# Adding the first residual in the out projection's banks, moving the FFN weights onto other buffers, and reordering the work behind the value products

## What was changed

- VectorE no longer forms `base`. A quarter of the out projection gets h added in its PSUM bank, is multiplied by the gate there, and is added to x into `xres`: three operations of a quarter in place of two.
- `xt` (x) and `hbuf` (h) have buffers of their own and are kept to the end. W1 and W2 lie over the operands of the even pairs, as does the high part of the hidden layer; their transfers wait for the first scores of the last step. The split halves of W1 lie over `Pt`.
- The casts of the weights (`cast_w`) wait for GpSimd's last sum, and the third `gelu` for the last split of the weights.
- In the last step the first column sums stand at slot 20 in place of 21.
- The lists behind the value products have another order.

```diff
-    dve_item("base", 0) + dve_item("normalise") + [(21, "column", 0), (22, "inverse", 0)] + dve_item("base", 1) + \
+    dve_item("normalise") + [(20, "column", 0), (22, "inverse", 0)] + \
     [(23, "out", 0), (None, "norm", 0), (31, "turn", 0), (None, "spread", 0)]
...
-TAIL_PE = [("out part", 0), ("lora", 0), ("lora", 1), ("out part", 1), ("column", 1), ("ffn1", 0), ("inverse", 1), ("turn", 1),
-           ("lora", 2), ("lora", 3), ("out", 2), ("ffn1", 1), ("turn", 2), ("ffn2", 0), ("out", 3), ("ffn1", 2),
-           ("turn", 3), ("ffn2", 1), ("ffn1", 3), ("ffn2", 2), ("ffn2", 3), ("ffn2", 4)]
-TAIL_M = [("lora", 0), ("lora", 1), ("out", 1), ("column", 1), ("inverse", 1), ("lora", 2), ("lora", 3), ("out", 2),
-          ("ffn2", 0), ("out", 3)] + [("ffn2", n) for n in range(1, 5)]
-TAIL_DVE = [("h3_low", 0), ("lora", 0), ("lora", 1), ("w_low", 0), ("out", 1), ("statistics", 1), ("column", 1), ("w_low", 1),
-            ("shift", 1), ("inverse", 1), ("lora", 2), ("lora", 3), ("h3_low", 1), ("w_low", 2), ("w_low", 3), ("out", 2),
-            ("statistics", 2), ("hidden", 0), ("shift", 2), ("hidden", 1), ("hidden", 2), ("hidden", 3), ("h3_low", 2),
-            ("ffn2", 0), ("out", 3), ("statistics", 3), ("shift", 3), ("hidden", 4), ("hidden", 5), ("h3_low", 3),
-            ("ffn2", 1), ("hidden", 6), ("hidden", 7), ("ffn2", 2), ("ffn2", 3), ("ffn2", 4)]
-TAIL_ACT = [("w_high", 0), ("w_high", 1), ("gelu", 0), ("norm", 1), ("gelu", 1), ("turn", 1), ("w_high", 2), ("w_high", 3),
-            ("gelu", 2), ("norm", 2), ("gelu", 3), ("turn", 2), ("gelu", 4), ("norm", 3), ("gelu", 5), ("turn", 3),
+TAIL_PE = [("out", 1), ("column", 1), ("lora", 0), ("lora", 1), ("inverse", 1), ("lora", 2), ("out", 2), ("lora", 3),
+           ("turn", 1), ("ffn1", 0), ("out", 3), ("turn", 2), ("ffn1", 1), ("ffn2", 0), ("turn", 3), ("ffn1", 2),
+           ("ffn2", 1), ("ffn1", 3), ("ffn2", 2), ("ffn2", 3), ("ffn2", 4)]
+TAIL_M = [("out", 1), ("column", 1), ("lora", 0), ("lora", 1), ("inverse", 1), ("lora", 2), ("out", 2), ("lora", 3),
+          ("out", 3)] + [("ffn2", n) for n in range(5)]
+TAIL_DVE = [("h3_low", 0), ("out", 1), ("column", 1), ("lora", 0), ("lora", 1), ("inverse", 1), ("statistics", 1), ("w_low", 0),
+            ("shift", 1), ("w_low", 1), ("lora", 2), ("h3_low", 1), ("w_low", 2), ("out", 2), ("statistics", 2),
+            ("lora", 3), ("shift", 2), ("hidden", 0), ("w_low", 3), ("hidden", 1), ("h3_low", 2), ("out", 3),
+            ("statistics", 3), ("shift", 3), ("hidden", 2), ("hidden", 3), ("ffn2", 0), ("h3_low", 3),
+            ("hidden", 4), ("hidden", 5), ("ffn2", 1), ("hidden", 6), ("hidden", 7), ("ffn2", 2), ("ffn2", 3), ("ffn2", 4)]
+TAIL_ACT = [("w_high", 0), ("w_high", 1), ("norm", 1), ("turn", 1), ("w_high", 2), ("gelu", 0), ("w_high", 3), ("gelu", 1),
+            ("norm", 2), ("turn", 2), ("norm", 3), ("gelu", 2), ("gelu", 3), ("turn", 3), ("gelu", 4), ("gelu", 5),
             ("gelu", 6), ("gelu", 7)]
...
-        xt, hbuf, w1_sb, w2_sb = shared(
-            [("xt", [P, NT, D], f32), ("hbuf", [P, NT, D], f32)],
-            [("w1_sb", [P, KD, HID], f32), ("w2_sb", [P, NH, D], f32)])
+        xt, hbuf = sb("xt", [P, NT, D]), sb("hbuf", [P, NT, D])
...
-        w1_h, w1_l, *even_pair = shared([(n, [P, KD, HID], f32r) for n in ("w1_h", "w1_l")], operands(0))
+        w1_sb, w2_sb, hid_h, *even_pair = shared([("w1_sb", [P, KD, HID], f32), ("w2_sb", [P, NH, D], f32)],
+                                                 [("hid_h", [P, 2, NH, QT], f32r)], operands(0))
...
-        wd, silu_bc, ws, ws_h, ws_l, hid_h, Pt = shared(
+        wd, silu_bc, ws, ws_h, ws_l, w1_h, w1_l, Pt = shared(
...
-            [("hid_h", [P, 2, NH, QT], f32r)], [("Pt", [P, P_RING, HALF], f32)])
+            [(n, [P, KD, HID], f32r) for n in ("w1_h", "w1_l")], [("Pt", [P, P_RING, HALF], f32)])
...
                 if p == NP - 1:
-                    sp.wait_ge(base_done, NHALF)
+                    sp.wait_ge(t_ready, T_AT["score", p, 0] + 1)
                     for n in W_PIECES:
                         load_w(n)
...
             def cast_w(n):
+                act.wait_ge(add_done, ADDS * NP)
...
             def gelu(n):
                 q = n // 2
+                if n == 2:
+                    act.wait_ge(w_split, 4)
...
             def first_residual(q):
...
+                dve.tensor_tensor(rows, rows, hbuf[:, TPQ * q:TPQ * (q + 1), :], ALU.add).then_inc(x1_done, 1)
+                dve.wait_ge(x1_done, 2 * q + 1)
                 dve.tensor_tensor(rows, rows, row(2, TPQ), ALU.mult).then_inc(x1_done, 1)
-                dve.wait_ge(x1_done, q + 1)
-                dve.wait_ge(base_done, NHALF)
-                dve.tensor_tensor(sl, rows, sl, ALU.add).then_inc(m_used, 1)
+                dve.wait_ge(x1_done, 2 * q + 2)
+                dve.tensor_tensor(sl, rows, xt[:, TPQ * q:TPQ * (q + 1), :], ALU.add).then_inc(m_used, 1)
...
-            def base(half):
-
-                tiles = slice(TPH * half, TPH * (half + 1))
-                dve.tensor_tensor(xres[:, tiles, :], hbuf[:, tiles, :], row(2, TPH), ALU.mult).then_inc(gated_h, 1)
-                dve.wait_ge(gated_h, half + 1)
-                dve.tensor_tensor(xres[:, tiles, :], xres[:, tiles, :], xt[:, tiles, :], ALU.add).then_inc(base_done, 1)
```

More of the change, by code:

```diff
@@ L348, in build @@
             sem(n) for n in ("normed_x", "centred", "modulated", "shifted", "normed_h", "normed"))
-        gates_done, gated_h, base_done = sem("gates_done"), sem("gated_h"), sem("base_done")
+        gates_done = sem("gates_done")
         c_high, swap_split, pair_split, wv_split = (sem(n) for n in ("c_high", "swap_split", "pair_split", "wv_split"))
@@ L1400, in _ @@
                         guard_gates()
-                    elif what == "base":
-                        base(n)
                     elif what == "max2":
```

## The computation

```
x = L0_attn_x                                  # 8 x 1024 x 256, one batch on each core
h = layernorm(x) * (1 + ca) + sa
attn(h): softmax(q k / 8) v, 16 heads of 64    # q, k rotated
x1 = x + ga * (attn(h) @ w_out.T + h)          # ga: the guarded gate; the residual inside is h
h3 = layernorm(x1) * (1 + cb) + sb
even, odd = rows of tokens 1..16 of h3
W1' = W1 + scale * even[:4] x odd[:4]          # 1024 x 256
W2' = W2 + scale * even[4:] x odd[4:]          # 256 x 1024
out = x1 + gb * (gelu(h3 @ W1'.T + b1) @ W2'.T + b2)
```

## Where the time went without the edit

| | |
|---|---|
| median of 3 runs | 501.59 us (486.06 to 516.0) |
| the profiled execution | 486.01 us |
| its span, slowest core (core 4) | 484.1 us |
| spans of the 8 cores | 480.0 to 484.1 us |
| TensorE (PE) busy | 462.2 us, 95% |
| GpSimd (POOL) busy | 332.0 us, 69% |
| VectorE (DVE) busy | 352.8 us, 73% |
| ScalarE (ACT) busy | 226.3 us, 47% |

### Its profile

One profiled execution on the slowest core, in us unless ns is written; L12 is line 12 of the kernel. 1 busy time (PEld: TensorE's weight loads), 2 busy tenths in 40 slices (PEclk: granted clock), 3 DMA queues, 4 the chain that ended last, 5 costly groups with the idle time before them and its releaser, 6 DMA issues.

```text
span 484.1 us, 7805 instructions; the slowest of 8 cores (480.0 to 484.1 us)
## 1 busy us (share of the span) xinstructions
PE 462.2 (95%) x2816; PEld 281.3 (58%) x2816; DVE 352.8 (73%) x532; ACT 226.3 (47%) x446; POOL 332.0 (69%) x271
## 2 busy tenths in 40 slices
PE   6989999899999999999999999999999798999997
PEld 6756544544545445455454545545453474989997
DVE  2776878778888789788888878978659835676442
ACT  1353454544465544645436454464454223755560
POOL 1252358579889989989998998988999919202100
PEclk9999999999999999999999999999999799999999
DMA  6700020001200010120120001011012050000001
GB/s 187 232 1 1 26 84 2 1 1 46 56 2 39 15 48 0 46 56 2 45 56 1 29 21 43 0 46 44 3 62 71 1 173 2 0 2 15 8 23 45
DMA packets 13318, 18.59 MB, mean 38 GB/s; under 512 B 5728, under 2 KB 9312, under 8 KB 13024
## 3 DMA queue, kind: packets, MB, share of 16 engines
q1 hardware_dynamic: 12976, 18.02, 12.3%
q10 hardware_dynamic: 304, 0.07, 0.1%
HBM read 12.66 MB, written 1.11 MB: 28 GB/s over the span
## 4 chain that ended last, share of the span: by engine, by line
PE 75%; DVE 16%; issue 4%; DMA 3%; ACT 2%; POOL 0%; SPq 0%; DVEq 0%; ACTq 0%
PE O L782 19%; PE T L737 15%; PE M L548 8%; PE T L750 5%; DVE mxp L1206 5%; PE R L502 4%; PE T L622 4%; PE M L596 3%; PE T L531 3%; PE M L622 2%; PE R L622 2%; PE R L596 2%; DMA VS<-in_w_mod 2%; PE T L563 1%; DVE VS L1222 1%
## 5 line engine op out<-in xcount | busy, mean ns | idle before, releaser
L1082 POOL TENSOR_TENSOR acc<-acc,Pt 128x512 f32<-128x512 f32 x192 | 251.8, 1332 | 25.5 <-ACT Pt L942 14.3
L942 ACT ACTIVATE Pt<-T 128x512 f32<-128x512 f32 x256 | 135.7, 605 | 155.8 <-PE T L750 155.7
L1206 DVE TENSOR_REDUCE mxp<-M 128x2 f32<-128x1024 f32 x120 | 147.0, 1225 | 53.5 <-PE M L548 50.0
L782 PE MATMUL O<-Pt,Vp 128*64 128x512 f32 x512 | 126.7, 613 | 0.0
L782 PEld LDWEIGHTS O<-Pt,Vp 128*64 128x64 f32 x512 | 31.1, 137 | 61.1 <-issue 38.6
L548 PE MATMUL M<-k_high,q_high 64*128 64x512 f32 x250 | 58.8, 452 | 6.1 <-DVE mxp L1206 5.5
L548 PEld LDWEIGHTS M<-k_high,q_high 64*128 64x128 f32 x250 | 24.4, 183 | 63.2 <-DVE mxp L1206 32.7
L1082 POOL TENSOR_TENSOR acc<-Pt 128x512 f32<-128x512 f32 x32 | 42.5, 1350 | 15.4 <-ACT Pt L942 15.4
L1012 POOL TENSOR_TENSOR rstd<-ve,neg_half 128x4 f32<-128x4 f32 (+1 forms) x8 | 8.2, 1031 | 64.8 <-DVE ve L1120 64.8
L737 PE MATMUL T<-q_high,k_high 64*128 64x512 f32 x256 | 51.8, 399 | 0.7 <-ACT Pt L942 0.6
L737 PE MATMUL T<-q_high,k_low 64*128 64x512 f32 x256 | 50.8, 391 | 0.0
(11 more groups left out here) (202 smaller groups left out, 704.7 us busy)
## 6 DMA issues: line engine op xcount, KB each, us to landing
Vp<-VS SPq DMA_DIRECT2D x8, 512.0 KB, 3.0
rb<-inverse_sums SPq DMA_DIRECT2D x14, 256.0 KB, 3.8
w_sb<-in_w SPq DMA_DIRECT2D x8, 256.0 KB, 6.4
xt<-in_x SPq DMA_DIRECT2D x2, 512.0 KB, 9.8
wp<-in_w_pair SPq DMA_DIRECT2D x8, 128.0 KB, 3.8
cos_sin<-in_rope SPq DMA_DIRECT2D x1, 1024.0 KB, 10.4
VS<-in_w_mod SPq DMA_DIRECT2D x1, 1024.0 KB, 13.8
wo<-in_w_out SPq DMA_DIRECT2D x1, 1024.0 KB, 5.2
```

What stands on the lines that cost most here:

```text
L782: mm = pe.matmul(OB[DH * h:DH * h + DH, :], Vp[u][:, k, DH * h:DH * h + DH], Pt[:, (2 * i + h) % P_RING, :], start=(k == 0), stop=(k == NT ...
L942: act.activation(Pt[:, j % P_RING, :], bank[:, :], ACT.Exp, scale=SCALE).then_inc(t_used, 1)
L1082: added = pool.tensor_tensor(sl, Pt[:, (j - 2 + h) % P_RING, :] if k == 1 else sl, Pt[:, (j + h) % P_RING, :], ALU.add)
L1206: dve.tensor_reduce(mxp[:, part, at:NT:TPH, m % 2], MM[:, :, :], AX.X, ALU.max).then_inc(m_used, 2)
```

## A guess before measuring

TensorE, 95% busy, was taken as the bound, so only its holes and slow stretches could be won. 5.3 us won in the last step less about 1 us in the tail: about 4 us, 486.0 to 482 us, range 478 to 487.5.

## Measured

The kernel now needs 0.6% less time.

The changed kernel's profiled execution took 482.25 us, where that of the kernel before took 486.01 us. The ratio of the times is 0.994, with a 95% interval of 0.9922 to 0.9958: 2 to 4 us less.

The account below looks back on a forecast made before the run.

Parts of the forecast that it names:

- 5.3 us won in the last step: Last pair's step: the 2.7 us wait goes, plus 1.0 on inverse rows, 1.4 on value products, 0.2 on the projection.
- about 1 us lost behind it: Tail, behind the last step: net loss about 1 us from added VectorE additions and new waits, less one wait that goes.
- the whole clock loss: Behind the hole, granted clock 0.50 until about 386.3: drop goes, winning 1.0 us inverse rows, 1.4 value products, 0.2 projection.
- a faster first projection quarter: Projection behind the last step's value products: about 0.2 us won as the clock drop goes.
- the other terms of the forecast, 5.1: Last step: 2.7 us for the reciprocals' wait, about 1.0 us on inverse rows, 1.4 us on value products.
- about 1 us ahead of the third projection quarter: Tail: a wait that the new list brings before the third projection quarter, about 1 us.
- about 2 us ahead of the third transposition: Tail: new list's wait of about 2 us, since norm 2 stands behind the last cast and a gelu.
- the 1.26 us wait for the spread tokens: Tail: the wait for D_sb in the kernel before, 1.26 us, forecast to go.
- the third residual operation: Tail, VectorE: one more addition of 0.7 us for each quarter of the projection.
- What was foreseen to cost nothing: Tail: casts gated by GpSimd's adds, ending at 410.1 before; these move earlier, so no wait expected there.

## Afterwards

### Why the direction was right, and where the sum went wrong

The prediction was 482 us, 4 us less of span than before: 5.3 us won in the last step, about 1 us lost behind it. The profiled execution took 482.25 us and the ratio of the times is 0.994 (0.9922 to 0.9958), some 3 us less. Two stretches of each core tell why. The step, from the end of the last row maxima of the last pair to the first matmul of the first out projection quarter, fell from 20.0 to 15.3 us; the tail, from there to TensorE's last matmul, grew from 94.3 to 96.35 us. So 4.7 us were won and 2.1 us lost, both as means over eight cores, and 2.65 us are left.

**That 482 was met to 0.25 us is in part luck.** The gain was forecast 0.6 us too large and the loss some 1 us too small. The profiled executions differ by 3.76 us all the same, since the slowest core of the kernel before left the part ahead of the step 2.1 us later than that of the changed kernel (366.65 against 364.56 us), while the means of the eight cores agree there to 0.2 us, so this is scatter from core to core and not the change. Two other executions of the changed kernel took 483.14 and 483.57 us.

**The main cause of the gain is that VectorE no longer does the base ahead of the normalisation.** Before, the first half of the base took VectorE from 374.64 to 379.08 us, and TensorE stood still for 2.73 us, waiting for the column reciprocals, with the clock at its lower level (granted clock 0.50) behind the hole. The prediction said this and priced it at 5.3 us. Put back as dead work in the changed kernel (computed and not used), the base brought back the wait (2.36 to 3.87 us) and the lower clock on all eight cores, and the step went from 15.3 to 20.4 us. Moved behind the inverse multiplication in the kernel before, with all else as it was, it gave nearly all of the gain without any other part of the change: 20.0 to 15.8 us, at a ratio of 0.9911 (0.9876 to 0.9945). So neither the earlier column sums, nor the new buffers, nor the earlier transfers of the weights are needed for it. On cores without a clock loss 0.3 us are left to the rest of the change (15.4 against 15.1); there TensorE still waits 0.39 us for the reciprocals, so the column sums' earlier slot is the likely source, which no run shows alone.

**A part of that term was over-sized: the lower clock doesn't go with the hole alone.** The prediction let the whole clock loss go with the wait. In the changed kernel's profile core 4 still had a granted clock of 0.56 and 0.59 in the two windows behind the column sums, with TensorE busy throughout, and lost 1.6 us by it against the other seven cores, or 0.2 us of the mean. Another 0.2 us of the 5.3 were a faster first projection quarter, and there was nothing to win there: it took 7.17 us on core 4 before and after. Between the profiled core of before (20.1 us) and a core of the changed kernel at full clock (15.1 us) lie 5.0 us, close to the other terms of the forecast, 5.1.

**The step that failed is the price of the tail.** The prediction put "about 1 us" there. It had named both waits that came: about 1 us ahead of the third projection quarter (1.07 measured) and about 2 us ahead of the third transposition (1.88 measured, 0.19 before), less the 1.26 us wait for the spread tokens that went. Its own terms sum to 1.7 us, and the tail lost 1.8 us on six cores. So the sum was short by its own numbers. On the other two cores the clock fell behind the second column sums and the loss was 2.7 and 2.8 us.

**The larger part of that loss was put on no path.** The prediction laid the 2 us ahead of the third transposition to the order on ScalarE: the third norm stands behind the last cast and a gelu. It gave the third residual operation (the addition of h in the bank, on VectorE) 0.7 us a quarter, and put it on no path. The runs say that this operation is the larger part. In the table the old lists are those of the kernel before and the new ones those of the change; all four kernels have the new buffers and waits:

| tail stretch, us | residual in two operations | in three |
|---|---|---|
| old lists | 94.3 | 96.0 |
| new lists | 94.8 | 96.1 |

(cores whose granted clock stayed at 1.00 in the tail; the left column also forms the base, behind the inverse multiplication, where it cost the tail nothing in the kernel before). The third operation costs 1.7 us with the old lists and 1.3 with the new ones; the new lists cost 0.5 us with two operations, and 0.2 with three. The operation stands on VectorE ahead of the statistics of a quarter, which gate the norm, which gates the transposition that TensorE waits for. The order is the other part: with two operations and the new lists 1.15 of the 1.88 us of the third transposition's wait stay. With three operations and the third norm moved ahead of the gelu, the wait of 1.88 us went, but a wait of 0.73 us for ScalarE's next transposition came in its place, and only 0.9 us were won.

**What was foreseen to cost nothing cost nothing.** The casts now wait for GpSimd's last sums, and the weights lie in other buffers. With two-operation residuals, the old lists and these new places and waits, the tail is 94.3 us, that of the kernel before, on all six cores whose clock was not lowered. In the changed kernel GpSimd's sums were over at 405.8 us on core 4, 0.2 us ahead of the column sums that need them; the margin is thin, and with the third norm moved ahead these column sums waited 0.16 us for them on core 4.

So the change as a whole removed work that only stood in the wrong place, and paid for it with work on a path that is tight. The move alone leaves a sum of both stretches of 110.1 us; the whole change has 111.65, and the kernel before 114.3. The times, with ratios of 0.9911 and 0.994 whose intervals overlap, don't part the first two.

### What to carry to other kernels

Before work is removed from an engine, see what it only stands ahead of: here one reordering on VectorE gave 4.2 of the 4.7 us, because the same work fits under a projection that occupies TensorE for 7 us. An added operation that looks cheap (0.7 us a quarter, on an engine busy for 72% of the span) is priced by the chains that it stands in: here it cost 1.3 to 1.7 us, by way of the chain from a projection quarter through statistics and norm to the next transposition. And when new waits are named, their sum is written down from their own numbers. Where cores begin a stage at different times, measure from an event of that stage on every core: differences of 0.5 us were plain in the stretches that the times did not show.

### What the hardware showed that was not expected

The granted clock fell to its lower level without a hole in TensorE's work. Where the base stood ahead of the normalisation, with waits of 2.36 to 4.03 us, it fell on all 16 cores of two profiles, on two of them already ahead of the wait. In the six profiles in which the base does not stand there, it fell on 20 of 46 cores (two that ran at 0.81 later are left out), at the end of the 16 column sums, each of which moves one column (`128x1`), or up to 1.2 us behind them. The rest kept 1.00 in the same work, and the price was 1.6 to 1.7 us. In five of these profiles TensorE had no wait there; in the sixth, the kernel before with the base moved, it waited 0.39 us, and two of eight cores fell. On these two cores the DMA engines were all but idle then (a share of 0.04 or less), so the earlier transfers of the weights are not needed for the fall. In the changed kernel it also fell on two of eight cores behind the second column sums (0.50 from 408 to 410 us on core 1). What decides between cores can't be told from these traces. The Trainium skill, "TensorE: Matmul & The Clock Gate", section "What's actually happening", says that the clock is set by how busy TensorE has been lately, by a monitor that runs free and does not start with the kernel. That part of the cores falls and part does not, in one program, agrees with the second point; that no run here moved the column sums against the monitor leaves it unproved. The profile's busy time doesn't show the first point: on core 4 of the changed kernel TensorE counts as busy for 2.00 of 2.00 us in each window in which the clock was lower.

An addition on VectorE of two operands in SBUF takes nearly twice the time if it begins beside GpSimd's sums. The addition of the base, 128x1024, took 2.17 us while GpSimd summed and 1.23 us behind the end of these sums (at 382.4 us on core 4), in the run that moved the base. Over all cores of the five profiles with a base, the 52 that began during the sums took 2.17 to 2.19 us, also where the sums ended halfway through, and the 28 that began behind them 1.22 or 1.23 us. Its multiplication by the gate took 1.21 us behind the sums and anything from 1.22 to 2.35 us beside them. The Trainium skill, "GPSIMD Engine Reference", section "1. Specifications", says that GpSimd shares its SBUF interfaces with VectorE and that VectorE instructions with two SBUF inputs contend; these rows agree. In the kernel before, the first half of the base lay beside the sums on every core, at 2.3 and 2.2 us, ahead of the normalisation.
